# The six operands of the expert products first in SBUF, on multiples of 128 bytes

### Which function is being tuned?

```python
# attention part, for each batch (x: 256 x 256, ctx: 256 x 64)
sim = einsum(Q, K) / (sqrt(d) * H)
threshold = top_k(sim, 76)[-1]                 # per row
A = sigmoid(sim) * (sim >= threshold)
A = (A + A.T) * 0.5
x = x + (1 - gamma) * layernorm(x) + gamma * A
# experts, for all 1024 tokens
t = layernorm(x)
probs = softmax(t @ gate_w)                    # 8 experts, the best 2 are kept
combine = onehot of the best 2 * their normalised scores * alpha
h = gelu(einsum('th,ehi->eti', t, fc1_w) + fc1_b)
y = einsum('eti,eih->eth', h, fc2_w) + fc2_b
x = x + einsum('eth,te->th', y, combine)
```

### What does the change do?

The six tensors `w_hi`, `w_lo`, `xt_hi`, `xt_lo`, `h_hi` and `h_lo` are declared ahead of all others. By the declared sizes and the rounding to 32 bytes, `w_hi` and `w_lo` started 32 bytes past a multiple of 128 before, `xt_hi` and `xt_lo` 64 bytes past one, and `h_hi` and `h_lo` 96 bytes past one; all six start on a multiple of 128 bytes now. The other tensors move, but keep their distance from a multiple of 128. No instruction, wait or order changes.

```diff
@@ -90,6 +90,13 @@
+        w_hi = sb("w_hi", [P, EXPERTS, 2, CH, HID], F32R)
+        w_lo = sb("w_lo", [P, EXPERTS, 2, CH, HID], F32R)
+        xt_hi = sb("xt_hi", [P, 2, CH, N], F32R)
+        xt_lo = sb("xt_lo", [P, 2, CH, N], F32R)
+        h_hi = sb("h_hi", [P, LAG + 1, CH, N], F32R)
+        h_lo = sb("h_lo", [P, LAG + 1, CH, N], F32R)
 
         attn_sb = sb("attn_sb", [D, 2 * D + TOKENS])
@@ -115,8 +122,6 @@
         gate_parts = sb("gate_parts", [P, CH, 2, EXPERTS], F32R)
-        w_hi = sb("w_hi", [P, EXPERTS, 2, CH, HID], F32R)
-        w_lo = sb("w_lo", [P, EXPERTS, 2, CH, HID], F32R)
@@ -159,8 +164,6 @@
-        xt_hi = sb("xt_hi", [P, 2, CH, N], F32R)
-        xt_lo = sb("xt_lo", [P, 2, CH, N], F32R)
@@ -179,8 +182,6 @@
         h_act = sb("h_act", [P, 2, CH, N])
-        h_hi = sb("h_hi", [P, LAG + 1, CH, N], F32R)
-        h_lo = sb("h_lo", [P, LAG + 1, CH, N], F32R)
         acc = sb("acc", [P, 2, TILES, HID])
```

### Where does the old version spend its time?

One profiled execution on the slowest core, in us unless ns is written; L12 is line 12 of the kernel. 1 busy time (PEld: TensorE's weight loads), 2 busy tenths in 40 slices (PEclk: granted clock), 3 DMA queues, 4 the chain that ended last, 5 costly groups with the idle time before them and its releaser, 6 DMA issues.

```text
span 124.6 us, 2784 instructions
## 1 busy us (share of the span) xinstructions
PE 117.2 (94%) x894; PEld 108.4 (87%) x894; DVE 94.6 (76%) x412; ACT 83.1 (67%) x208; POOL 73.5 (59%) x91
## 2 busy tenths in 40 slices
PE   6986997899999999999999999999999999999990
PEld 3632664799999999999999999999999999999990
DVE  0088898979999989999979799999857229622581
ACT  4288798799997785484967954958546454556500
POOL 2089999759899625654596256446953444844400
PEclk9999999999999999999999999999999999999999
DMA  1899959998994000020000000200000002000002
GB/s 52 226 368 417 307 145 220 232 291 137 188 204 84 4 0 0 0 90 5 0 0 0 5 0 3 84 3 5 0 0 0 5 0 84 3 0 5 0 0 84
DMA packets 3488, 10.12 MB, mean 81 GB/s; under 512 B 432, under 2 KB 976, under 8 KB 3472
## 3 DMA queue, kind: packets, MB, share of 16 engines
q0 software_dynamic: 1584, 5.77, 20.7%
q1 hardware_dynamic: 1888, 4.16, 9.9%
HBM read 8.81 MB, written 1.05 MB: 79 GB/s over the span
## 4 chain that ended last, share of the span: by engine, by line
PE 77%; DVE 10%; DMA 4%; POOL 3%; issue 2%; ACT 1%; SPq 0%; DVEq 0%
PE p_h L468 37%; PE p_y L490 35%; DMA x_sb<-x 4%; DVE acc L1116 2%; PE p_g L423 2%; DVE top L935 1%; PE p_a L401 1%; POOL w_lo L692 1%; PE p_x L413 1%; ACT act_waste L559 1%; POOL rstd L677 1%; PE p_s L444 1%; PE p_g L431 1%; DVE above L895 1%; PE p_a L413 1%
## 5 line engine op out<-in xcount | busy, mean ns | idle before, releaser
L713 POOL TENSOR_TENSOR h_lo<-h_act,h_hi 128x512 fp32r<-128x512 f32 x31 | 40.2, 1302 | 32.8 <-ACT h_hi L599 30.0
L591 ACT ACTIVATE h_act<-p_h,small_sb 128x256 f32<-128x256 f32 x64 | 26.6, 467 | 21.0 <-PE p_h L468 20.8
L468 PE MATMUL p_h<-xt_hi,w_hi 128*128 128x256 f32 x128 | 33.1, 281 | 0.1
L468 PE MATMUL p_h<-xt_hi,w_lo 128*128 128x256 f32 x128 | 32.9, 279 | 0.0
L1116 DVE SCALAR_TENSOR_TENSOR acc<-p_y,comb,acc 128x256 f32<-128x256 f32 x55 | 23.9, 475 | 11.2 <-PE p_y L490 10.7
L490 PE MATMUL p_y<-w_hi,h_hi 128*128 128x256 f32 x126 | 25.7, 285 | 0.0
L468 PE MATMUL p_h<-xt_lo,w_hi 128*128 128x256 f32 x128 | 25.6, 281 | 0.0
L490 PE MATMUL p_y<-w_lo,h_hi 128*128 128x256 f32 x126 | 25.0, 279 | 0.0
L490 PE MATMUL p_y<-w_hi,h_lo 128*128 128x256 f32 x126 | 25.0, 280 | 0.0
L468 PEld LDWEIGHTS p_h<-xt_hi,w_hi 128*128 128x128 f32 x128 | 24.0, 188 | 0.4 <-issue 0.4
L468 PEld LDWEIGHTS p_h<-xt_hi,w_lo 128*128 128x128 f32 x128 | 24.1, 188 | 0.0
(11 more groups left out here) (148 smaller groups left out, 190.8 us busy)
## 6 DMA issues: line engine op xcount, KB each, us to landing
w_lo<-w POOLq DMA_DIRECT2D x6, 512.0 KB, 7.1
w_hi<-w POOLq DMA_DIRECT2D x5, 512.0 KB, 7.3
w_sb<-w SPq DMA_DIRECT2D x3, 512.0 KB, 6.2
x_sb<-x SPq DMA_DIRECT2D x1, 768.0 KB, 9.3
out<-acc SPq DMA_DIRECT2D x3, 256.0 KB, 2.5
x_sb<-x SPq DMA_DIRECT2D x1, 256.0 KB, 4.9
out<-acc SPq DMA_DIRECT2D x2, 128.0 KB, 2.0
attn_sb<-attn SPq DMA_DIRECT2D x1, 192.0 KB, 5.0
```

What stands on the lines that cost most here:

```text
L468: last = nc.tensor.matmul(dst, w_[:, e, 0, k, c * P:(c + 1) * P], v[:, b % 2, k, :], start=n == 0, stop=n == len(trio) - 1)
L591: last = nc.scalar.activation(h_act[:, s % 2, c], tiled(p_h[s % 2])[:, c, :], ACT.Gelu, bias=b1_sb[:, e, c:c + 1])
L713: nc.gpsimd.tensor_tensor(h_lo[:, s % (LAG + 1)], h_act[:, s % 2], h_hi[:, s % (LAG + 1)], ALU.subtract).then_inc(h_lo_ready, 1)
```

### What were the times without the change?

| | |
|---|---|
| time, median of 3 | 126.35 us |
| the profiled execution's own time | 126.36 us |
| its span in the profile | 124.6 us |
| TensorE matmul busy | 117.2 us (94%), 894 instructions |
| VectorE busy | 94.6 us (76%) |
| ScalarE busy | 83.1 us (67%) |
| GpSimd busy | 73.5 us (59%) |
| share of TensorE in the chain that ended last | 77% |
| granted TensorE clock, mean | 1.00 |

### What was predicted before the run?

TensorE was taken to bound the kernel from 23 us to the end. Its 768 matmuls at 117 ns make 89.9 us before and after, so no change: 126.2 us, with a range of 120.5 to 127.1 us.

### Faster or slower?

Change in run time: +1.5%.

The changed kernel takes 127.93 us (median of 6 runs, 127.74 to 129.52) against 126.09 us before (6 runs, 125.98 to 127.4; the first three of them gave the 126.35 us above): a ratio of 1.0153, 95% interval 1.0112 to 1.0194. It is slower, and the time lies above the predicted range of 120.5 to 127.1 us. The profiled execution took 127.95 us, with a span of 126.1 us; before it was 126.36 us, with 124.6 us.

A forecast was written before the change was run, and what follows sets the result against it.

The forecast's parts named there:

- That TensorE bounds the kernel, and that only the price of one matmul can move the time: From 23 us to the end TensorE was taken as the bound, so faster writes by other engines would be off the path.
- That a float32r matmul of 256 columns costs 117 ns wherever its operands lie: In up, gate and down products, 117 ns each whatever the place; 768 of them take 89.9 us before and after.
- The rival in the prediction: Every start off a multiple of 128 pays alike; 784 matmuls give back 5.5 us, to 120.9 us; faster by over 1%: 0.38.
- The way to the slower side: TensorE's reads meet other engines' writes in the same memory: 2 ns for each of 768 matmuls, 127.9 us; chance of slower 0.07.

### Why was the prediction wrong?

The prediction was 126.2 us, no change, with a range up to 127.1 us; measured were 127.93 us, 1.5% more than before. A gap is the time from the start of one expert matmul to the start of the next. An up product has its weights in `w` and its moving operand in `xt`, a down product its weights in `h` and its moving operand in `w`.

- **That TensorE bounds the kernel, and that only the price of one matmul can move the time: right.** TensorE is busy for the whole of each stretch between 40 and 120 us before and after, at a granted clock of 1.00, and the other three engines' busy times moved by 0.2 us at most. The move to the front of SBUF is neutral by itself: with the six tensors first but at their old distances from a multiple of 128, the kernel took 126.35 us, a ratio of 1.0004 with 1 well inside the interval.
- **That a float32r matmul of 256 columns costs 117 ns wherever its operands lie: wrong. This is the step that failed.** The prediction compared matmuls whose moving operand starts 32 or 64 bytes past a multiple of 128, found 117 ns in both, and concluded that places don't matter. It looked at each operand by itself. What counts is where the weights of the array and the moving operand start in relation to each other, and before the change no pair of them was at distance zero: the up products had 32 bytes between them, the down products 64. The comparison could not show what distance zero costs.
- **The main cause: the change put the weights and the moving operand of every expert matmul at a distance of zero modulo 512 bytes (their starts differ by a multiple of 512), and there the matmuls lock to one every 120 ns instead of 117.4.** The mean gap rose from 117.41 to 119.77 ns, and 768 matmuls times 2.36 ns are 1.8 us, which is the loss (1.84 us between the medians). With all six tensors first, but each 32 bytes past a multiple of 128, so that none is aligned and the distance is still zero, the kernel took 128.03 us at 119.8 ns. With the six in their old region of SBUF, but at multiples of 512 bytes from each other, it took 128.03 us as well. With `h` alone moved 64 bytes away, the down products, which read it, fell to 116.4 ns and the up products, which don't, stayed at 119.8 ns. With both `xt` and `h` 64 bytes from `w` the kernel took 125.01 us at 115.6 ns, faster than before the change.
- **The rival in the prediction, an extra cost of every start off a multiple of 128, with 120.9 us: wrong.** The gap of a float32r matmul is 7 ns longer than that of a bf16 matmul of the same width, and the rival took these 7 ns for the cost of misplacement. With all six tensors on multiples of 128 the gap grew instead, from 117.41 ns to 119.77 ns at the front of SBUF and to 118.84 ns in the old region. No run shows what the 7 ns are. In the Trainium skill, the page "TensorE: Matmul & The Clock Gate", section "Wait — 56ns, not 53.3ns?", puts consecutive bf16 matmuls at N / 2.4 GHz plus about 2.5 ns, by which an estimate for 256 columns is 109.2 ns; the warming matmuls in bf16 agree with it (three take 0.49 us, the last of them 0.27, so that they follow each other at 0.11 us). No float32r layout here reached it over a whole kernel; the lowest mean was 115.6 ns.
- **The way to the slower side, writes of other engines that meet TensorE's reads, was priced at 2 ns a matmul and 127.9 us.** The size fits by chance. The mechanism is not what the runs show: with the tensors in the same region and the same writes by the other engines, 32 bytes of empty space ahead of `w`, of `xt` and of `h` brought 126.35 us, and `xt` and `h` 64 bytes from `w` brought 125.01 us. With a chance of 0.07 the slower side was held far too unlikely.

How the distance acts was not measured further. In the trace the weights of the next matmul load while the moving operand of the present one streams (before the change a load of 0.19 us starts at 60.81, a matmul of 0.28 us at 60.81, and the matmul that uses the loaded weights at 60.92), so TensorE reads two places of SBUF at once. Where the matmuls lock, these loads take 191 to 192 ns on average instead of 188 to 189. That these two reads get in each other's way, and least so 64 bytes apart, is the reading that fits, but it is argued and not shown. In the Trainium skill, the page "SBUF — State Buffer", section "A bandwidth-pool intuition that's wrong (but worth ruling out)", gives TensorE a second, independent read port for its weight loads. By that their place should not matter to the moving operand; the runs here differ (119.9 ns at distance zero, 115.7 ns at 64 bytes in the up products), and the measurement decides.

Open as well: whether the pattern repeats every 256 or every 512 bytes (128 bytes apart gave 118.8 ns, multiples of 512 gave 120, 256 wasn't tried), and what else sets the gap where nothing locks. With `w` and `h` at the same places, 64 bytes apart, down products took 115.6 ns when `xt` lay 64 bytes from `w` and 116.4 ns when it lay at distance zero, though they don't read `xt`; so the gaps seem to depend on the matmuls ahead of them too. At the same 64 bytes, but with `w` 32 bytes past a multiple of 128 and `xt` 32 bytes from `w`, they took 117.2 ns, and no run tells the two differences apart. So the runs show what distance zero costs and that 64 bytes in both kinds of product was the best layout tried, not a price for each distance.

### What carries over to other kernels?

When TensorE runs float32r matmuls back to back, look at where weights and moving operand start relative to each other, not at whether each is aligned: the six tensors here all have sizes that are multiples of 512 bytes, so laying them out one behind the other brought distance zero, the worst of those tried, to all 768 expert matmuls. 64 bytes of empty space between `w` and the other four was worth 2.3% against that layout (125.01 against 127.93 us), and the kernel was faster than before the change too (a ratio of 0.9883, interval 0.9812 to 0.9954). When a profile seems to show that a property doesn't matter, ask first whether the rows at hand contain the case that the change makes.

### What did the runs show of the hardware that I had not expected?

- A run of float32r matmuls of 256 columns has a rhythm that locks: at distance zero between its operands nearly every gap becomes exactly 120 ns, 288 cycles at the granted 2.4 GHz, after some matmuls at 117 to 118. With `xt` and `h` 64 bytes from `w`, gaps of 113 to 114 ns are the most frequent (366 of 740), about 272 cycles.
- A shift of 64 bytes changes such a run by up to 4.2 ns a matmul (119.9 to 115.7 ns in the up products), 3.5%, without any wait or clock that shows it: from 60 to 80 us TensorE is busy without a break either way. In the profile it is seen in how many matmuls fit into a window (176 in those 20 us against 170), and the lock in the means of one matmul (283 to 284 ns in the up products of the changed kernel against 279 to 281 before) and of one weight load (191 to 192 ns against 188 to 189).
- The gate matmuls, with 16 columns of weights and the same moving operand as the up products, kept 117 ns in the changed kernel. With all six tensors 32 bytes past a multiple of 128 they took 114 ns on average, which I can't explain. By the declared sizes `xt` starts 128 bytes from the gate weights there, modulo 512, a distance at which the expert matmuls took 118.8 ns; there are only four gate matmuls in a row, so the two may not compare.
